# Chunked finish, router and dispatch with fixed expert regions, and message weights read from PSUM

## The chip, the cores and the metric

The kernel runs on one core of one Trainium2 chip. The metric is the device time of one execution in microseconds (us). Three executions of the kernel before took 4438.02, 4440.9 and 4441.99 us; their median is 4440.9 us.

## The reference, cut to what matters

A graph layer over N = 6250 nodes with 256 features, in float32. 206,250 edges `(src, dst)` are given.

```
xn = layernorm(x)
# graph attention, 4 heads of 64: per edge a softmax weight over the edges of its row
e   = leaky_relu(h_l[row] + h_r[col], 0.2);  ex = exp(e - segment_max(e)[row])
out = segment_sum(ex / segment_sum(ex)[row] * h[col])
x = x + gnn(xn) + mix(xn)            # mix: linear attention
# experts: layernorm, router, top 2 of 8, each a 256 -> 1024 -> 256 network with exact gelu
u = layernorm(x);  probs = softmax(u @ Wr + br);  two largest, weights normalised
n = layernorm(u);  y_e = gelu((n * ln_g[e] + ln_b[e]) @ W1[e] + b1[e]) @ W2[e] + b2[e]
x = x + sum over the two chosen e of weight * y_e
```

## The kernel before, in words

The nodes are 49 tiles of 128 rows. `X` (49 tiles x 256) and `acc` (49 tiles x 4 heads x 65) stay in SBUF. The program is a row of blocks. A block ends with a barrier of all engines, and then starts the next. Inside a block each engine has its own program, in the order in which it is written, and semaphores bind them; nothing plans or reorders.

**Edges** (the end of `gps_layer_kernel`). The sorted edges are worked off in 113 steps of 16 tiles of 128 edges (4 groups g of 4 tiles). GpSimd gathers 16 tiles of rows from a table in DRAM per step, one indirect DMA per tile (L1055), into a ring of 3 buffers `rows`. ScalarE copies the right logits (`hr_kept`, L1070), TensorE turns them (L1235), VectorE runs two scans for group maxima (L1118, L1121), TensorE turns them back (L1239), VectorE makes logits, ScalarE the exponentials (L1074). Then, per group, VectorE scales two of the four tiles by the edge weight (`messages`, L1186), ScalarE the other two in 8 pieces (L1083), and TensorE sums (L1259). `add_sums` (L1172, L1179) of VectorE adds the sums of the step before into `acc`. `row_masks` (L1106) makes the mask of the next step. The message weight is the 65th column of the same `rows` tile, so both inputs of L1186 lie in SBUF. At the end of the block VectorE divides all of `acc` by the sums of weights and adds it to `X` (L1216 to L1220), in four instructions over 49 tiles.

**Router** (first block of `experts`). VectorE: `bn_stats` of 49 tiles (L1395), `moments`, then per tile u = (x - mean) * rstd (L1414) and `bn_stats` of u (L1416). TensorE turns u (L1497) and multiplies with Wr (L1507); ScalarE copies between (L1365). Then VectorE chooses two experts for all 49 tiles at once (`choose`, arrays of 128 x 392), counts, gets sums over partitions from TensorE (`count_summed`), and makes from the counts of all tokens the slot of each. An expert begins at the slot where the one before it ends, rounded up to a group of 256, so no slot is known before all tokens are counted. SyncE meanwhile fills all of `in_slots` with zeros (8 DMAs) and copies `X` to `sums` (7 DMAs).

**Dispatch** (second block). Per tile, VectorE makes u again (L1543), the slot numbers (L1547), the twice normed row (L1549) and two tags (L1550, L1551); ScalarE doubles the row (L1559); GpSimd writes the rows of the tile to both their slots (L1572), 98 indirect DMAs.

**Experts** (third block). 56 groups of 256 slots; SyncE loads the slots (L1647) and the weights of the group's expert (L1651, L1655), the other engines compute, and GpSimd adds the results into `sums` (L1669). A last block copies `sums` to the output.

Of the kernel before, what the change touches and what calls it, by code (L numbers as in the profile page):

```python
# [4 lines left out]
FP32 = mybir.dt.float32  # L5
# [887 lines left out]
def attention(nc, v):  # L893
# [6 lines left out]
    VT = GT // 2  # L900
# [6 lines left out]
    with ExitStack() as s:  # L907
# [65 lines left out]
        with ExitStack() as s2:  # L973
# [22 lines left out]
            den = sb(s2, "den", [P, NT, HEADS])  # L996
# [5 lines left out]
            ps_sum = pb(s2, "ps_sum", [P, GP, 512])  # L1002
            ps_left = ps_left_bank[:, 0:BT * 3 * HEADS].rearrange("p (t q h) -> p t q h", t=BT, h=HEADS)
# [3 lines left out]
                      "below_made", "extras_made", "exp_made", "acc_cleared", "in_row_turned", "in_row_kept", "messages_made", "last_messages_made", "summed", "row_chain", "delta_made",  # L1007
                      "scale_made", "carried", "part_made", "acc_added", "ready", "finish_chain"])
# [80 lines left out]
            def _(dve):  # L1089
# [91 lines left out]
                def messages(n, u, g):  # L1181
                    heads = heads_of(u)
                    if g == 0:
                        wait(dve, "exp_made", n + 1)
                    t = g * GT
                    dve.tensor_tensor(heads[:, t:t + VT, :, 0:HD], heads[:, t:t + VT, :, 0:HD],  # L1186
                                      heads[:, t:t + VT, :, HD:HP].broadcast_to([P, VT, HEADS, HD]), ALU.mult).then_inc(S["messages_made"], 1)

                def step(i, u):
# [5 lines left out]
                    for g in range(GP):  # L1195
                        if exists(n - 1):
# [16 lines left out]
                c = Chain(dve, S["finish_chain"])  # L1213
                c.straight()
                a4 = acc[:, :, :].rearrange("p t (h c) -> p t h c", h=HEADS)
                c.link(dve.tensor_scalar(den[:], a4[:, :, :, HD], 1e-16, None, ALU.add))  # L1216
                c.link(dve.reciprocal(den[:], den[:]))
                c.link(dve.tensor_tensor(a4[:, :, :, 0:HD], a4[:, :, :, 0:HD], den[:].unsqueeze(3).broadcast_to([P, NT, HEADS, HD]), ALU.mult))
                x4 = X[:, :, :].rearrange("p t (h c) -> p t h c", h=HEADS)
                c.link(dve.tensor_tensor(x4, x4, a4[:, :, :, 0:HD], ALU.add))  # L1220
# [44 lines left out]
def experts(nc, v):  # L1265
    P, N, D, NT, LAST, KC, NE, FH, FC, LN_EPS = (v[k] for k in ("P", "N", "D", "NT", "LAST", "KC", "NE", "FH", "FC", "LN_EPS"))
# [8 lines left out]
    in_slots = nc.dram_tensor("in_slots", [EG * SG, W], FP32).ap()  # L1275
    sums = nc.dram_tensor("sums", [NT * P + SG, D], FP32).ap()

    with ExitStack() as s:
        mean1, rstd1, mean2, rstd2 = (sb(s, n, [P, NT]) for n in ("mean1", "rstd1", "mean2", "rstd2"))
        slot_of = sb(s, "slot_of", [P, NT, 2])  # L1280
        weight = sb(s, "weight", [P, NT, 2])
        expert_of = sb(s, "expert_of", [1, EG], I32)
        gains = sb(s, "gains", [P, 2, NE * KC])
        b1t = sb(s, "b1t", [P, NE * FC])
        b2_all = sb(s, "b2_all", [P, NE * D])
        tokens = sb(s, "tokens", [P, NT])
# [3 lines left out]
        with ExitStack() as s2:  # L1290
            stats = sb(s2, "f_stats", [P, NT, 6])
            tmp, sig = (sb(s2, n, [P, NT]) for n in ("f_tmp", "f_sig"))
            u_tile = sb(s2, "u_tile", [P, 2, D])
# [3 lines left out]
            prob, sel, sel2, rest, pos = (sb(s2, n, [P, NT, NE]) for n in ("prob", "sel", "sel2", "rest", "pos"))  # L1297
            red = sb(s2, "red", [P, NT])
            order = sb(s2, "order", [P, NE])
            tri = sb(s2, "f_tri", [P, P])  # L1300
            count, before, start, groups_f = (sb(s2, n, [P, NE]) for n in ("f_count", "f_before", "f_start", "f_groups"))
            zero8 = sb(s2, "zero8", [P, NE])
            groups_i = sb(s2, "f_groups_i", [P, NE], I32)
            reached = sb(s2, "f_reached", [1, EG, NE])
            gno = sb(s2, "gno", [1, EG, NE])
            expert_f = sb(s2, "expert_f", [1, EG])
            zero = sb(s2, "zero", [P, 14, W])
            gb_rows = sb(s2, "gb_rows", [NE * KC, 2, P])
            b1_rows = sb(s2, "b1_rows", [NE * FC, P])
            ps_u = [pb(s2, f"ps_u{i}", [P, 512]) for i in range(2)]  # L1310
# [3 lines left out]
            names = ("f_loaded", "zeroed", "slots_cleared", "f_chain", "f_moments", "f_sigma", "u_made", "u_turned", "ut_kept", "logits_done",  # L1314
                     "logits_kept", "logits_shifted", "prob_made", "counted", "count_summed", "weights_turned")
            S = {n: sem(n) for n in names}
            block = s2.enter_context(nc.Block())
            FILL = 14 * P

            @block.sync  # L1320
            def _(sp):
# [8 lines left out]
                sp.wait_ge(S["zeroed"], 1)  # L1330
                rows = in_slots.shape[0]
                assert rows % P == 0
                n = 0
                for r in range(0, rows, FILL):
                    m = min(FILL, rows - r)
                    sp.dma_start(in_slots[r:r + m, :].rearrange("(p t) c -> p t c", p=P), zero[:, 0:m // P, :]).then_inc(S["slots_cleared"], 16)
                    n += 16
                sp.dma_start(sums[NT * P:NT * P + SG, :].rearrange("(p t) c -> p t c", p=P), zero[:, 0:ST, 0:D]).then_inc(S["slots_cleared"], 16)
                for t0 in range(0, NT, 7):
                    sp.dma_start(sums[t0 * P:(t0 + 7) * P, :].rearrange("(t p) c -> p t c", p=P), X[:, t0:t0 + 7, :]).then_inc(S["slots_cleared"], 16)  # L1340
                sp.wait_ge(S["slots_cleared"], n + 16 * (1 + NT // 7))

            @block.gpsimd
            def _(pool):
                pool.memset(zero[:], 0.0).then_inc(S["zeroed"], 1)
                pool.iota(order[:], pattern=[[-1, NE]], base=NE, channel_multiplier=0, allow_small_or_imprecise_dtypes=True).then_inc(S["zeroed"], 1)
                pool.iota(gno[:], pattern=[[1, EG], [0, NE]], base=0, channel_multiplier=0, allow_small_or_imprecise_dtypes=True).then_inc(S["zeroed"], 1)
                pool.memset(zero8[:], 0.0).then_inc(S["zeroed"], 1)
                pool.iota(tokens[:], pattern=[[P, NT]], base=1, channel_multiplier=1, allow_small_or_imprecise_dtypes=True)
                pool.iota(nobody[:], pattern=[[P, ST]], base=NT * P + 1, channel_multiplier=1, allow_small_or_imprecise_dtypes=True)  # L1350

            @block.scalar
            def _(act):
                def sigma(n):
                    act.wait_ge(S["f_moments"], n)
                    act.activation(sig[:], tmp[:], ACT.Sqrt).then_inc(S["f_sigma"], 1)

                sigma(1)

                def tile(i, u):  # L1360
                    t = i * 2 + u
                    act.wait_ge(S["u_turned"], t + 1)
                    if not isinstance(i, int) or i > 0:
                        act.wait_ge(S["logits_done"], t - 1)
                    act.activation(ut[:, u, :, :], ps_u[u][:, 0:D].rearrange("p (k c) -> p k c", k=KC), ACT.Copy).then_inc(S["ut_kept"], 1)  # L1365

                def pair(i):
                    tile(i, 0)
                    tile(i, 1)
# [493 lines left out]
```

## Time and profile before

| | |
|---|---|
| median of three executions | 4440.9 us |
| profiled execution, its own time | 4436.94 us |
| its span | 4435.1 us |
| granted TensorE clock, mean | 0.785 of full speed |
| VectorE busy | 3134.4 us (71%) |
| TensorE matmul busy | 2538.2 us (57%) |
| GpSimd busy | 2086.3 us (47%) |
| ScalarE busy | 1938.8 us (44%) |

The span is the stretch from the first to the last instruction of the profiled execution. Busy shares are means over blocks that are bound in different ways, so the table alone does not say what bounds any of them; the views by stretch and in order of time do.

### The profile page before, as it was taken

The page shows a single profiled execution, that of the slowest core. Times are in us where ns is not written, and L with a number is a line of the kernel's source. Part 1 is how long each engine was busy: PE and PEld are TensorE (multiplying, and loading weights), DVE is VectorE, ACT ScalarE, POOL GpSimd, SP SyncE. Part 2 cuts the span into 40 slices and gives each one's busy share as a digit, 9 for nine tenths or more (in the row PEclk, how much of TensorE's full clock was granted, in tenths as well). Part 3 has the DMA queues.
Part 4 walks back from the last instruction along what each step waited for, and adds up shares of the span by engine and source line. Part 5 has one row for each costly group of instructions (what it writes and reads, how often), then busy time and mean ns, then how long its engine had stood idle before and what let it go on. Part 6 is the DMA issues. An engine that isn't in the chain of part 4 may idle for free. (4 is left out here: it accounts for less than half of the span.)

```text
span 4435.1 us, 69317 instructions
## 1 busy us (share of the span) xinstructions
PE 2538.2 (57%) x15043; PEld 2007.4 (45%) x15043; DVE 3134.4 (71%) x8106; ACT 1938.8 (44%) x5940; POOL 2086.3 (47%) x2037
## 2 busy tenths in 40 slices
PE   0011156444666666666665666666663506999996
PEld 0011134322444444444444444444442506999996
DVE  7999977655666666666666666666667746888885
ACT  3000022243545545554544554554552114777774
POOL 0000000006777777777777777777773072222222
PEclk9975578676877787777777778777876557999998
DMA  2000000004444444444444444444442425777775
GB/s 73 0 0 0 1 32 28 11 13 145 129 132 128 128 133 128 128 133 128 127 131 129 128 131 130 128 127 133 128 128 66 186 103 176 211 212 210 210 210 168
DMA packets 257405, 514.65 MB, mean 116 GB/s; under 512 B 57277, under 2 KB 163591, under 8 KB 255569
## 3 DMA queue, kind: packets, MB, share of 16 engines
q0 software_dynamic: 107616, 268.44, 22.6%
q1 hardware_dynamic: 140784, 234.70, 16.5%
q10 hardware_dynamic: 8960, 11.04, 0.7%
q8 instruction: 13, 0.21, 0.0%
q14 instruction: 32, 0.25, 0.0%
HBM read 452.74 MB, written 66.75 MB: 117 GB/s over the span
## 5 line engine op out<-in xcount | busy, mean ns | idle before, releaser
L1055 POOL DMA_INDIRECT rows<-table,indices x1808 | 1803.3, 997 | 1558.4 <-DMA indices<-columns 1010.2
L1259 PE MATMUL ps_sum<-rows,keys 128*128 128x265 f32 x3616 | 1109.7, 458 | 252.4 <-ACT rows L1083 248.9
L1259 PEld LDWEIGHTS ps_sum<-rows,keys 128*128 128x128 f32 x3616 | 774.6, 225 | 489.4 <-ACT rows L1083 215.5
L1083 ACT ACTIVATE rows<-rows 128x64 f32<-128x64 f32 x3616 | 908.2, 338 | 0.0
L1118 DVE TENSOR_TENSOR_SCAN ps_hr<-lane_breaks,ps_hr 16x512 f32<-16x512 f32 x113 | 137.5, 1217 | 467.0 <-PE ps_hr L1235 462.5
L1179 DVE SCALAR_TENSOR_TENSOR acc<-acc,scale,part 128x65 f32 x1808 | 399.0, 283 | 66.5 <-DVE part L1172 17.8
L1669 POOL DMA_INDIRECT sums<-acc,token_i x112 | 179.4, 1601 | 551.8 <-DVE acc L1744 525.0
L1247 PE MATMUL ps_turned<-identb,in_row_t 128*128 128x128 bf16 x1808 | 228.5, 267 | 293.4 <-DVE rows L1141 212.4
L1079 ACT ACTIVATE keys<-ps_turned 128x512 f32<-128x512 bf16 x452 | 265.5, 587 | 253.3 <-PE ps_turned L1247 253.3
L1172 DVE TENSOR_TENSOR part<-ps_sum,scale 128x260 f32<-128x260 f32 x452 | 193.7, 429 | 240.1 <-issue 238.9
L1817 PE MATMUL ps_y<-w_parts,hid 128*128 128x256 f32 x2688 | 337.3, 285 | 11.2 <-DVE hid L1778 8.2
L1805 PE MATMUL ps_h<-xt,w_parts 128*128 128x256 f32 x2688 | 334.0, 284 | 13.2 <-DVE xt L1766 13.2
L1817 PEld LDWEIGHTS ps_y<-w_parts,hid 128*128 128x128 f32 x2688 | 325.5, 191 | 24.4 <-DVE hid L1778 23.1
L1247 PEld LDWEIGHTS ps_turned<-identb,in_row_t 128*128 128x128 bf16 x1808 | 151.8, 117 | 406.2 <-DVE rows L1141 172.1
L1805 PEld LDWEIGHTS ps_h<-xt,w_parts 128*128 128x128 f32 x2688 | 328.7, 193 | 13.6 <-issue 13.6
L1063 ACT ACTIVATE scale<-delta 128x32 f32<-128x32 f32 x113 | 25.9, 229 | 670.1 <-DVE delta L1161 670.1
L1186 DVE TENSOR_TENSOR rows<-rows 128x512 f32<-128x512 f32 x452 | 309.8, 685 | 0.2 <-ACT rows L1074 0.2
L1706 ACT ACTIVATE acc<-ps_h,b1t 128x256 f32<-128x256 f32 x448 | 211.4, 473 | 179.3 <-PE ps_h L1805 172.4
L1239 PE MATMUL ps_top<-ident,in_group 128*128 128x128 f32 x452 | 103.2, 369 | 306.8 <-DVE in_group L1121 306.8
L1239 PEld LDWEIGHTS ps_top<-ident,in_group 128*128 128x128 f32 x452 | 66.0, 183 | 340.9 <-DVE in_group L1121 340.9
L279 ACT ACTIVATE acc<-ps_across 128x512 f32<-128x512 f32 x14 | 8.4, 598 | 374.6 <-PE ps_across L459 374.6
L1722 DVE TENSOR_TENSOR w_parts<-acc,w_parts 128x1024 fp32r<-128x1024 f32 x112 | 132.2, 1222 | 48.8 <-ACT w_parts L1681 48.8
(334 smaller groups left out, 3939.2 us busy)
## 6 DMA issues: line engine op xcount, KB each, us to landing
acc<-in_L_ffn_W_dram SPq DMA_DIRECT2D x112, 1024.0 KB, 7.2
ranks<-ranks_kept SPq DMA_DIRECT2D x113, 512.0 KB
rows<-table,indices POOLq DMA_INDIRECT x1808
in_slots<-zero SPq DMA_DIRECT2D x8, 1806.0 KB, 19.8
acc<-in_slots SPq DMA_DIRECT2D x56, 258.0 KB
table<-acc ACTq DMA_DIRECT2D x49, 130.0 KB, 1.9
sums<-X SPq DMA_DIRECT2D x7, 896.0 KB, 10.2
X<-in_x_dram SPq DMA_DIRECT2D x6, 1024.0 KB
```

Of the source, the lines that this page charges most:

```text
L1055: pool.indirect_dma_start(rows[:, u, t, 0:TW], None, table, bass.IndirectOffsetOnAxis(indices[:, u, t:t + 1], 0)).then_inc(S[f"gathered{u} ...
L1079: act.activation(in_row[:, g * GT:(g + 1) * GT, :].rearrange("p k r -> p (k r)"), ps_turned[:], ACT.Copy).then_inc(S["in_row_kept"], 1)
L1083: act.activation(heads[:, t, h, 0:HD], heads[:, t, h, 0:HD], ACT.Copy, scale=heads[:, t, h, HD:HP]).then_inc(S["last_messages_made"], 1)
L1172: dve.tensor_tensor(part[:, g % 2], ps_sum[:, g, 0:TW].rearrange("p (h c) -> p h c", h=HEADS), scale[:, 1, :, g:g + 1].broadcast_to([P, HE ...
L1179: dve.scalar_tensor_tensor(a, a, scale[:, 0, h, g:g + 1], part[:, g % 2, h, :], ALU.mult, ALU.add).then_inc(S["acc_added"], 1)
L1186: dve.tensor_tensor(heads[:, t:t + VT, :, 0:HD], heads[:, t:t + VT, :, 0:HD], heads[:, t:t + VT, :, HD:HP].broadcast_to([P, VT, HEADS, HD] ...
L1247: ins = pe.transpose(ps_turned[:, k * P:(k + 1) * P], in_row_t[:, t * P:(t + 1) * P], identb[:])
L1259: ins = pe.matmul(ps_sum[:, g, 0:TW + HEADS + 1], in_row[:, g * GT + k, :], rows[:, u, g * GT + k, 0:TW + HEADS + 1], start=(k == 0), stop ...
L1669: pool.indirect_dma_start(sums, bass.IndirectOffsetOnAxis(token_i[:, u, j:j + 1], 0), slot_out[:, u, j, :], None, compute_op=ALU.add).then ...
L1706: act.activation(hid_full[:, f, :], ps_h[f % HB][:, 0:SG], ACT.Gelu, bias=b1t[:, bass.ds(e * FC + f, 1)]).then_inc(S["gelu_done"], 1)
L1805: ins = pe.matmul(ps_h[f % HB][:, 0:SG], w1_parts[:, u, a, k, f * P:(f + 1) * P], xt[:, u, b, k, :], start=(n == 0 and k == 0), stop=(n == ...
L1817: ins = pe.matmul(ps_y[u][:, j, :], hid[:, a, f, j * P:(j + 1) * P], w2_parts[:, u, b, f, :], start=(f == 0 and n == 0), stop=(f == FC - 1 ...
```

## The change

Edges: at the start of the messages of a step VectorE copies the weights of its half of the tiles (128 x 32) into columns 320 to 351 of the four `ps_sum` banks, which the sums (columns 0 to 264) do not use, then does `add_sums` of group 0, and then multiplies with the weights read from PSUM. The order of group 0 is so: wait for the exponentials, copy, `add_sums(n-1, 0)`, `messages(n, 0)`; it was `add_sums(n-1, 0)`, wait, `messages(n, 0)`. The four finishing instructions leave the block.

Finish, router and dispatch are one block, worked in chunks of 7, 12, 12, 11 and 7 tiles. Each expert gets a fixed region of `in_slots` (51 groups of 256), so the slot of a token is the start of the region plus the running count of its expert, known as soon as its chunk is counted. Not all of `in_slots` is zeroed now, only 256 slots past the end of each expert (8 DMAs after the last chunk) and one zero block. A table `place_of` says which group of the memory a group of work reads.

```diff
+            weights = ps_sum[:, :, 320:320 + VT * HEADS].rearrange("p g (k h) -> p g k h", k=VT)
                     if g == 0:
                         wait(dve, "exp_made", n + 1)
+                        dve.tensor_copy(weights, heads[:, :, :, HD].rearrange("p (g k) h -> p g k h", g=GP)[:, :, 0:VT, :]).then_inc(S["weights_kept"], 1)
+                        if exists(n - 1):
+                            add_sums(n - 1, g)
+                        wait(dve, "weights_kept", n + 1)
                     dve.tensor_tensor(heads[:, t:t + VT, :, 0:HD], heads[:, t:t + VT, :, 0:HD],
-                                      heads[:, t:t + VT, :, HD:HP].broadcast_to([P, VT, HEADS, HD]), ALU.mult).then_inc(S["messages_made"], 1)
+                                      weights[:, g].unsqueeze(3).broadcast_to([P, VT, HEADS, HD]), ALU.mult).then_inc(S["messages_made"], 1)
...
+    CHUNKS = (7, 12, 12, 11, 7)
...
+            # ScalarE
+                sigma(0, var1, sig1, 1)
+                for c in range(len(CHUNKS)):
+                    keep_turned(c)
+                    sigma(c, var2, sig2, 2)
+                    if c + 1 < len(CHUNKS):
+                        sigma(c + 1, var1, sig1, 1)
+                    act.wait_ge(S["logits_shifted"], c + 1)
+                    act.activation(prob[:, tiles(c), :], prob[:, tiles(c), :], ACT.Exp).then_inc(S["prob_made"], 1)
+                    normed_twice(c)
...
+            # VectorE
+                def finished(c):
+                    link(dve.tensor_tensor(a4, a4, den[...] broadcast, ALU.mult))
+                    dve.tensor_tensor(x4, x4, a4, ALU.add).then_inc(S["x_final"], 1)
+                    ... bn_stats of the tiles of the chunk, moments(c, 1, ...)
+                def normed(c):
+                    ... reciprocal, per tile u into acc[:, t, 0:D] and bn_stats of it, moments(c, 2, ...)
...
+                finished(0)
+                normed(0)
+                for c in range(len(CHUNKS)):
+                    if c + 1 < len(CHUNKS):
+                        finished(c + 1)
+                    shifted(c)
+                    routed(c)
+                    placed(c)
+                    if c + 1 < len(CHUNKS):
+                        normed(c + 1)
...
+            # GpSimd
+                for c in range(len(CHUNKS)):
+                    pool.wait_ge(S["tagged"], c + 1)
+                    for j in range(CHUNKS[c]):
+                        pool.wait_ge(S["doubled"], 2 * (FIRST[c] + j) + 2)
+                        for n in range(2):
+                            pool.indirect_dma_start(in_slots, ... slot_tile[:, c % 2, j, n:n + 1] ..., v_tile[:, c % 2, j, n, :])
...
+            # SyncE, experts
+                    place = sp.value_load(place_of[0:1, bass.ds(g, 1)], min_val=0, max_val=ZERO_BLOCK)
```

`shifted` adds the bias, takes the maximum off and makes rstd2 and a shift; `routed` is `choose` twice, the counts and the weights; `placed` adds the running counts, scans, and writes the slot numbers and tags of the chunk into one of two buffers (c % 2); `normed_twice` is ScalarE making the twice normed row for both copies, in two activations of 128 x 256 per tile. Both wait, from chunk 2 on, for the dispatch of the chunk two before. The loops over tiles are written out instead of looped.

## Rows read from the trace of the kernel before

**Rows 1.** By stretch: length, busy us of each engine, TensorE clock, DMA share, GB/s.
```profile
1012.00:3397.50 2385.50, 1484.25 (x8136) 1075.09 (x8136) 1538.60 (x5085) 1200.50 (x4408) 1803.29 (x1808) 0.78 0.45 128
3397.50:3428.80 31.30, 0.00 (x0) 0.00 (x0) 28.15 (x4) 0.01 (x1) 0.01 (x1) 0.50 0.00 0
3428.80:3545.30 116.50, 65.91 (x301) 62.45 (x301) 86.50 (x255) 22.40 (x54) 4.32 (x6) 0.50 0.51 194
3545.30:3683.70 138.40, 0.00 (x0) 0.00 (x0) 53.44 (x245) 20.44 (x49) 95.64 (x98) 0.50 0.26 94
```

**Rows 2.** One line's instructions, L1055: ns min/median/max, first and last start.
```profile
L1055 POOL DMA_INDIRECT rows<-table,indices x1808: 949/953/1666, 1012.1 to 3365.1; - x181
  issue: 548.2, 1799
```

**Rows 3.** Order of time, edges, GpSimd and VectorE: start us, us, instruction.
```profile
3357.46 0.88 DVE L1179 SCALAR_TENSOR_TENSOR acc<-acc,scale,part 128x65 f32 x4
3358.08 0.95 POOL L1055 DMA_INDIRECT rows<-table,indices  x1 [0.30 <-issue]
...
3359.34 0.95 POOL L1055 DMA_INDIRECT rows<-table,indices  x1 [0.30 <-issue]
3359.34 0.43 DVE L1172 TENSOR_TENSOR part<-ps_sum,scale 128x260 f32<-128x260 f32 x1 [0.32 <-issue]
...
3360.60 1.64 POOL L1055 DMA_INDIRECT rows<-table,indices  x1 [0.30 <-issue]
3360.71 0.69 DVE L1186 TENSOR_TENSOR rows<-rows 128x512 f32<-128x512 f32 x1
```

**Rows 4.** Who waited for L1070 (`hr_kept`): us, times.
```profile
  PE ps_hr L1235: 37.8, 13
```

**Rows 5.** Order of time, first scan (L1118) of two steps, six steps apart.
```profile
3246.32 1.22 DVE L1118 TENSOR_TENSOR_SCAN ps_hr<-lane_breaks,ps_hr 16x512 f32<-16x512 f32 x1 [4.31 <-PE ps_hr L1235]
...
3369.65 1.22 DVE L1118 TENSOR_TENSOR_SCAN ps_hr<-lane_breaks,ps_hr 16x512 f32<-16x512 f32 x1 [4.99 <-PE ps_hr L1235]
```

**Rows 6.** Order of time, inside one step: the mask and its first reader.
```profile
3363.92 0.74 DVE L1106 TENSOR_SCALAR in_row_t<-ranks,iota_p 128x2048 bf16<-128x2048 bf16 x1
...
3368.24 0.67 PEld L1230 LDWEIGHTS ps_left<-left,in_row_t 128*128 128x128 bf16 x16
```

**Rows 7.** Order of time, VectorE: the finish, and the statistics of 49 tiles.
```profile
3399.27 13.22 DVE L1218 TENSOR_TENSOR acc<-acc,den 128x12544 f32<-128x12544 f32 x1
...
3428.82 16.11 DVE L1395 BATCH_NORM_STATS2 f_stats<-X 128x6 f32<-128x256 f32 x49 [3.07 <-PEq L118]
```

**Rows 8.** Order of time, router: a wide operation, small ones, the count's wait, a table load.
```profile
3428.79 1.28 ACT L1356 ACT_TABLE_LOAD   x1 [38.30 <-PEq L118]
...
3527.58 0.57 DVE L1446 TENSOR_TENSOR sel<-prob,weight 128x392 f32<-128x392 f32 x1
3528.18 0.57 DVE L1447 TENSOR_TENSOR sel<-sel,order 128x392 f32<-128x392 f32 x1
...
3537.26 0.17 DVE L1462 TENSOR_SCALAR f_groups_i<-ps_s 128x8 int32<-128x8 f32 x1 [1.19 <-PE ps_s L1519]
3537.47 0.17 DVE L1463 TENSOR_SCALAR f_groups_i<-f_groups_i 128x8 int32<-128x8 int32 x1
```

**Rows 9.** Order of time, TensorE turning two tiles of u in turn.
```profile
3450.65 0.68 PE L1497 MATMUL ps_u<-ident,u_tile 128*128 128x128 f32 x2
...
3451.93 0.69 PE L1497 MATMUL ps_u<-ident,u_tile 128*128 128x128 f32 x2
```

**Rows 10.** One line's instructions, L1572, and the first load of experts after it.
```profile
L1572 POOL DMA_INDIRECT in_slots<-d_v,d_slot x98: 965/969/1101, 3547.3 to 3671.5; - x98
...
3683.66 0.37 SPq L1647 DMA_DIRECT2D acc<-in_slots  x1
```

**Rows 11.** Order of time, dispatch: ScalarE's copy of a row of 256.
```profile
3656.82 0.42 ACT L1559 ACTIVATE d_v<-d_v 128x256 f32<-128x256 f32 x1 [2.15 <-DVE d_v L1549]
```

More of the change, by code:

```diff
@@ L1338, in _ @@
[L1338 to L1341, printed above, removed]
+                cleared = S["slots_cleared"]
+                sp.wait_ge(S["constants_ready"], 7)
@@ L1343, in _ @@
+                sp.wait_ge(S["ends_made"], 1)
+                for e in range(NE):
+                    end = sp.value_load(ends_i[0:1, e:e + 1], min_val=e * RB * SG, max_val=e * RB * SG + NT * P)
+                    sp.dma_start(in_slots[bass.ds(end, SG), :].rearrange("(p t) c -> p t c", p=P), zero[:]).then_inc(cleared, 16)
+                sp.wait_ge(cleared, 16 * (2 + len(CHUNKS) + NE))
             @block.gpsimd
             def _(pool):
-                pool.memset(zero[:], 0.0).then_inc(S["zeroed"], 1)
@@ L1352, in _ @@
+                for u in range(2):
+                    pool.wait_ge(S[f"dispatched{u}"], uses(len(CHUNKS) + (len(CHUNKS) + u) % 2))
             @block.scalar
             def _(act):
[L1354 to L1365, printed above, removed]
@@ new lines, in normed, with u @@
+                def normed(c):
+                    dve.wait_ge(S["f_sigma1"], c + 1)
+                    link(dve.reciprocal(rstd1[:, tiles(c)], sig1[:, tiles(c)]))
+                    def u(t):
+                        dve.tensor_scalar(acc[:, t, 0:D], X[:, t, :], mean1[:, t:t + 1], rstd1[:, t:t + 1], ALU.subtract, ALU.mult).then_inc(S["u_made"], 1)
+                    u(FIRST[c])
+                    for t in range(FIRST[c], FIRST[c + 1]):
+                        if t + 1 < FIRST[c + 1]:
+                            u(t + 1)
+                        dve.wait_ge(S["u_made"], t + 1)
+                        last = tick(dve.bn_stats(stats[:, 1, t, :], acc[:, t, 0:D]))
+                    need(last)
+                    moments(c, 2, mean2, rstd2, var2)
@@ new lines, in choose @@
+                def choose(c, values, n):
+                    T = CHUNKS[c]
+                    top, one = weight[:, tiles(c), n], chosen[:, n, 0:T, :]
+                    orders = order[:].unsqueeze(1).broadcast_to([P, T, NE])
+                    link(dve.tensor_reduce(top, values, AX, ALU.max))
+                    link(dve.tensor_tensor(one, values, each(top, c), ALU.is_equal))
+                    link(dve.tensor_tensor(one, one, orders, ALU.mult))
+                    link(dve.tensor_reduce(red[:, 0:T], one, AX, ALU.max))
+                    link(dve.tensor_tensor(one, each(red[:, 0:T], c), orders, ALU.is_equal))
```

390 lines of the change are left out of this document (183 added, 207 removed).

## The prediction, written before the changed kernel ran

> **What bounds the kernel now.** I first read the busy time by stretch [rows 1]. Four stretches matter: edges, finish, router, dispatch. The edges take 2385.5 us and no engine fills them. GpSimd is the busiest, with 1803 us, and the rows of its gather show more: its only idle time is 0.30 us between two issues, 548.2 us in 1799 cases, and it never waits for a buffer [rows 2]. So it sets the pace: (3365.1 - 1012.1) / 1807 x 16 = 20.83 us per step of 16 gathers. A gather takes 953 ns in the median and 1666 at most; the mean of 1803.3 / 1808 = 997 puts 80 us of excess into the stretch. In the order of time the excess has a cause: the gather of 3360.60 takes 1.64 us, 0.69 more than the median, and 0.11 us after its start L1186 begins, which takes 0.69 us; the gather that begins together with L1172, which reads PSUM and SBUF, takes 0.95 [rows 3]. I read this as an exclusive hold: while a tensor_tensor with both inputs in SBUF runs, GpSimd cannot do what it does at the start of a gather.
>
> But the consumers of the gathers are nearly as slow. TensorE waited for `hr_kept`, ScalarE's first work on gathered rows, only 37.8 us in total [rows 4], and the six steps from scan 3246.32 to scan 3369.65 took 123.33 / 6 = 20.56 us each [rows 5]. So the edges are bound by two loops 0.27 us apart.
>
> Finish, router and dispatch are a chain: VectorE alone (28.15 of 31.30 us), VectorE with small work of TensorE, then 98 indirect DMAs of GpSimd from 3547.3 to 3671.5, 1.28 us apart, with VectorE mostly waiting [rows 1, 10]. GpSimd does nothing of weight in the router's 116.5 us.
>
> **Edges, part by part.** *Weights in PSUM.* L1186 then has one input in SBUF, as L1172 has. I expect gathers at 953 ns and a GpSimd pace of 16 x (0.953 + 0.30) = 20.05 us. GpSimd then runs ahead and the consumers' loop takes over with 20.56 us: 112 x (20.83 - 20.56) = 30 us less. The ends are 0 (consumers unchanged by an earlier gather) and 112 x (20.83 - 20.05) = 87 us (they follow all the way). I take 30; the wait of 37.8 us is the row nearest to it [rows 4]. Late then is TensorE, whose four groups of sums stand ahead of turning `hr_kept`.
>
> *The copy.* 32 elements cost about 0.2 us by the 0.17 us of an 8-element operation [rows 8]. `add_sums` of group 0 now queues behind the wait for the exponentials, and behind it all further VectorE work of the step. VectorE waits 4.99 us before the next scan, and its mask of 3363.92 is ready 3.6 us before TensorE's first use at 3368.24 [rows 5, 6]. I take 0; with that cover gone it would be 113 x 0.25 = 28 us. Reading PSUM: L1172 needs 0.43 us for 260 elements and L1186 0.69 for 512; less 1/0.96 ns per element (13.22 us for 12544 [rows 7]) that leaves 0.16 and 0.15, so I take no longer message.
>
> The Trainium skill (VectorE: DVE Perf Modes, section "The TRN2 errata") gives a VectorE operation from PSUM a fixed cost of 120 cycles against 58 from SBUF. An estimate by this page is 62 / 0.96 = 65 ns per message, 113 x 4 x 0.065 = 29 us of VectorE time, which speaks against the change. The trace shows no such difference, and by the page too it would fall into the 4.99 us.
>
> **The joined block.** Zero is the end of the edges. Before, the first load of experts comes at 3683.66 - 3397.50 = 286.2 us. Unit costs of VectorE: an operation on n elements that waits for the one before follows it after 0.2 + n / 960 us (0.60 for 392, 0.21 for 8 [rows 8]); a tile of bn_stats 16.11 / 49 = 0.33 [rows 7], and I price u, also of 256 elements, the same.
> - Change of block 31.30 - 28.15 = 3.1. Sums of weights, reciprocal and small tables 2.5 (28.15 - 2 x 13.22 = 1.7 for the first two).
> - `finished` of T tiles: two operations of 0.2 + 0.267 T, T x 0.33, moments 1.2 and links: 1.8 + 0.863 T, so 7.8, 12.2, 12.2, 11.3, 7.8.
> - `normed`: 1.7 + 0.66 T, so 6.3, 9.6, 9.6, 9.0, 6.3, and 0.5 for the first square root.
> - Router part of a chunk (16 + 12 linked operations on 56 to 96 elements at 0.21 to 0.3, 0.65 for the exponential, 0.6 of the count's 1.19 wait [rows 8]): 8.3 to 8.9. Five of them are 43 us; before, the same part took 22.
>
> Chunk 0 is tagged at 3.1 + 2.5 + 7.8 + 6.8 + 12.2 + 8.3 = 40.7. Chunk 1 follows after 9.6 + 12.2 + 8.9 = 30.6, at 71.3, chunk 2 at 101, chunk 3 at 128, chunk 4 at 147.
>
> GpSimd: chunk 0 takes 14 x 1.28 = 17.9 us [rows 10]. The hold of rows 3 comes back here, longer. The two tensor_tensor of `finished` have both inputs in SBUF and run 3.2 us each for 12 tiles. A GpSimd operation under way ends, the next is held, so each costs its length less half a period, 2.6 us: 5.2 for chunk 0, which ends at 64 and leaves GpSimd idle until 71.3. From there 84 x 1.28 = 107.5 us, with 4.7 of hold from `finished(3)` and 2.5 from `finished(4)`: 186. It stays behind VectorE (chunk 1 done at 107 against 101, chunk 2 at 140 against 128, chunk 3 at 168 against 147), so it bounds the rest, and two buffers suffice. From the last start to the first load of experts 3683.66 - 3671.5 = 12.2 us pass [rows 10], as now; a second register load of SyncE adds 0.7 (0 to 2, the 12.2 holding several such). First load at 186 - 1.3 + 12.2 + 0.7 = 197.6, instead of 286.2: 88.6 us less. Bounds of the hold are 0 and 13 us, of VectorE's chunks 10% either way, which moves chunk 1 by 7.
>
> The rule of the Trainium skill (SBUF - State Buffer, section "Who interferes with whom") is that a VectorE instruction with two SBUF inputs contends with a GpSimd instruction that reads SBUF, and one with at most one such input, outside the two-port modes, does not. By this rule the 7 us of hold stay in the sum and the router's 0.3 us operations would add to it; without the rule the first load comes at 190. The trace agrees for L1186 and for L1172.
>
> *What is hidden.* ScalarE's two activations per tile at 0.42 [rows 11] are 10 us for 12 tiles, before tiles are turned at 1.3 us each [rows 9], 16 us: 27 against 30 us of VectorE between the same points for chunks 1 and 2. For chunks 3 and 4 VectorE waits 1 and 5 us, already in 128 and 147, under GpSimd's cover. Nine more table loads of 1.28 us [rows 8] lie in ScalarE's waits; with no cover, 11 us of VectorE, of which 3 reach chunk 1. The zeroing after the last chunk starts at about 148 and has until 186. The 14 MB of zeros that go away cost nothing now. The experts do the same 56 groups: 0.
>
> **Sum.** The profiled execution took 4436.94 us. 4436.9 - 30 - 88.6 = 4318.3; the median lies 4.0 above that execution, so about **4322 us**.
>
> **The rivals.**
> 1. *The consumers do not gain.* The wait of 37.8 us may be harmless, or the copy may eat what it gives. For it: TensorE waited for gathered rows in only 13 of 113 steps. Against it: GpSimd's 20.83 is the mean of all steps, and six in a row took 20.56. 4322 + 30 = 4352, with the copy on the path 4380.
> 2. *The consumers follow GpSimd* to 20.05: 4322 - 57 = 4265. Against it: the near tie of rows 4 and 5.
> 3. *VectorE bounds the joined block*, its linked operations or its waits for ScalarE costing 30% more: chunk 4 at 190, the end at 190 + 18 + 11.6 = 220: 4322 + 22 = 4344.
> 4. *VectorE becomes the loop of the edges* and the kernel slower: if a message with a weight from PSUM took 2.0 us instead of 0.69, four of them add 5.3 and the copy 0.2, past the 3.6 us of cover at the mask by 1.9: 113 x 1.9 = 215 us, 4322 + 30 + 215 = 4567. It decides from a loss of 0.8 us per step (88.6 / 113), a message of 1.7 us. L1172 speaks against it.
> 5. *The hold does not go*, since something other than the second SBUF input makes it. The time is that of rival 1; the gather rows tell them apart.
>
> **How the numbers follow.** Forecast 0.57, rival 1 with 5 0.20, rival 3 0.10, rival 2 0.08, rival 4 0.02, other 0.03. The forecast's own range is 4322 with 10 to 15 us each for edges and block, 4300 to 4345. With rivals 1 and 3 taken in, and part of the way to 2, the range is 4288 to 4366. The measurement can tell 0.2%, 9 us, from no change. Faster 0.97, same 0.01, slower 0.02.
>
> **What would show it.** Gathers of L1055 with a mean near 955 ns and GpSimd waiting for a buffer; scans 20.5 us apart without steps of over 22; messages at 0.69 us; the dispatch starting 40 us after the edges and taking some 145, with one gap after the first 14; operations of 3 to 4 us among the dispatches beside `finished`. It is wrong if gathers still average 990, if scans stay at 20.8, or if GpSimd waits for tags in chunks 2 to 4.

## The result

Four executions took 4368.78 to 4370.56 us, median **4368.95**, beside 4441.02 for the kernel before: a ratio of 0.9842 [0.9826, 0.9858]. The kernel is faster, by 72 us or 1.6%, where 119 us were forecast, and 4368.95 lies 3 us outside the range. The profiled execution took 4368.78 us, its span 4367.0.

The same stretches as in [rows 1], the joined block in place of three (length, busy us of each engine, TensorE clock, DMA share, GB/s):

```profile
1012.00:3422.10 2410.10, 1502.28 (x8136) 1091.96 (x8136) 1584.24 (x5197) 1194.65 (x4408) 1748.56 (x1808) 0.77 0.44 127
3422.10:3616.40 194.30, 66.50 (x317) 63.06 (x317) 125.61 (x402) 82.28 (x172) 107.54 (x105) 0.50 0.35 120
3616.40:4367.00 750.60, 686.88 (x5600) 673.20 (x5600) 609.51 (x952) 510.22 (x953) 179.37 (x112) 0.96 0.71 204
```

The edges are 2410.1 us long, 24.6 **longer** than 2385.5. The block is 194.3 us to the first load of experts, 91.9 shorter than 286.2. What follows took 751.4 before and 750.6 now. So the miss is in the edges. Between the profiled execution (4368.78 us) and the one that was forecast (4318.3) it is 50.5 us: 54.6 in the edges, where 30 were forecast as a gain and 24.6 came as a loss, less 3.3 that the block and 0.8 that the experts gave beyond the forecast. Between the medians it is 47, as the 4.0 us that were added for the median did not come.

Two sizes in the description of the change are to be read otherwise. The copied weights take eight columns, 320 to 327, in each of the four `ps_sum` banks (`320 + VT * HEADS`, with 2 x 4), and the region of an expert is 26 groups of 256 slots (`NT * P // SG + 2`), not 51.

The gathers did what was forecast all the same. One line's instructions (ns min/median/max, first and last start; idle us and times):

```profile
L1055 POOL DMA_INDIRECT rows<-table,indices x1808: 947/953/1454, 1012.3 to 3375.2; - x181
  DMA indices<-columns: 1055.9, 52
  issue: 567.4, 1756
```

The mean is 1748.56 / 1808 = 967 ns instead of 997, the longest 1454 instead of 1666, and GpSimd stands still 52 times for something else than the next issue (the first of these is the 1012.3 us ahead of the first gather, the other 51 are some 44 us together). It runs ahead of the consumers, and the edges are longer although their former bound is faster. So the consumers became slower.

One step in order of time, messages' part (start us, us, instruction, idle before and what ended it):

```profile
3353.05 1.22 DVE L1118 TENSOR_TENSOR_SCAN ps_hr<-lane_breaks,ps_hr 16x512 f32<-16x512 f32 x1 [2.94 <-PE ps_hr L1231]
...
3358.13 0.32 ACT L1074 ACTIVATE rows<-below 128x64 f32<-128x64 f32 x1 [1.14 <-DVE below L1140]
...
3358.48 0.22 DVE L1185 COPY ps_sum<-rows 128x32 f32<-128x32 f32 x1 [0.23 <-ACT rows L1074]
...
3359.31 0.43 DVE L1172 TENSOR_TENSOR part<-ps_sum,scale 128x260 f32<-128x260 f32 x1 [0.60 <-issue]
...
3360.69 0.68 DVE L1190 TENSOR_TENSOR rows<-rows,ps_sum 128x512 f32<-128x512 f32 x1
3360.80 0.95 POOL L1055 DMA_INDIRECT rows<-table,indices  x1 [0.30 <-issue]
...
3361.72 3.49 PE L1255 MATMUL ps_sum<-rows,keys 128*128 128x265 f32 x8 [1.51 <-ACT rows L1083]
```

Two things are to be seen. The gather of 3360.80 starts 0.11 us after the message and takes 0.95; before, one that started 0.11 us ahead of the message took 1.64 [rows 3]. And between the copy, done at 3358.70, and L1172 at 3359.31 VectorE stands idle for 0.60 us, for nothing that the profile names ("issue"). Ahead of L1172 the program of VectorE reads `b`, the row of `acc` that L1179 adds to, from memory into a register (`block_number`). The kernel before has the same idle time in front of its L1172:

```profile
3207.44 0.24 DVE L1141 TENSOR_TENSOR rows<-top,last_of 128x80 f32<-128x80 f32 x1
3208.27 0.43 DVE L1172 TENSOR_TENSOR part<-ps_sum,scale 128x260 f32<-128x260 f32 x1 [0.59 <-issue]
3208.85 0.88 DVE L1179 SCALAR_TENSOR_TENSOR acc<-acc,scale,part 128x65 f32 x4 [0.16 <-DVE part L1172]
```

But there it runs beside ScalarE's exponentials (L1074), for which `add_sums` did not wait; now it stands behind the wait for them. In the median L1172 starts 0.45 us after the exponentials end in the kernel before, and 0.94 us after them in the changed one.

The block, GpSimd's dispatch:

```profile
3462.82 1.02 POOL L1379 DMA_INDIRECT in_slots<-d_v,d_slot  x1 [35.63 <-ACT d_v L1404]
...
3470.51 0.97 POOL L1379 DMA_INDIRECT in_slots<-d_v,d_slot  x1 [0.30 <-issue]
3471.79 3.37 POOL L1379 DMA_INDIRECT in_slots<-d_v,d_slot  x1 [0.30 <-issue]
3475.46 3.08 POOL L1379 DMA_INDIRECT in_slots<-d_v,d_slot  x1 [0.30 <-issue]
...
3492.44 0.97 POOL L1379 DMA_INDIRECT in_slots<-d_v,d_slot  x1 [7.54 <-ACT d_v L1404]
...
3501.41 3.18 POOL L1379 DMA_INDIRECT in_slots<-d_v,d_slot  x1 [0.30 <-issue]
...
3529.80 1.91 POOL L1379 DMA_INDIRECT in_slots<-d_v,d_slot  x1 [0.30 <-issue]
```

and VectorE beside its first long pair, which is `finished(2)`:

```profile
3470.95 3.35 DVE L1437 TENSOR_TENSOR acc<-acc,den 128x3072 f32<-128x3072 f32 x1
3474.34 3.36 DVE L1438 TENSOR_TENSOR X<-X,acc 128x3072 f32<-128x3072 f32 x1
```

The dispatch starts 40.7 us after the edges, has one gap of weight (7.54 us, after the first 14 writes), and slows down only beside the tensor_tensor of `finished`: 3.37 and 3.08 us against 0.97.

### The profile page after: what moved, and what is told of

Its sections match the earlier page's. It is cut to its first block and busy times, and to the rows that moved or that the text cites. A ratio compares the mean times of both kernels' runs of the same rounds, so it can differ in the third digit from the quotient of the medians.

```text
span 4367.0 us, 68614 instructions
## 1 busy us (share of the span) xinstructions
PE 2556.3 (59%) x15059; PEld 2023.8 (46%) x15059; DVE 3137.8 (72%) x8116; ACT 1972.0 (45%) x6009; POOL 2039.2 (47%) x2038
## 5 line engine op out<-in xcount | busy, mean ns | idle before, releaser
L1055 POOL DMA_INDIRECT rows<-table,indices x1808 | 1748.6, 967 | 1623.3 <-DMA indices<-columns 1055.9
L1255 PE MATMUL ps_sum<-rows,keys 128*128 128x265 f32 x3616 | 1135.1, 466 | 268.1 <-ACT rows L1083 231.3
L1255 PEld LDWEIGHTS ps_sum<-rows,keys 128*128 128x128 f32 x3616 | 790.0, 230 | 506.1 <-ACT rows L1083 227.4
L1179 DVE SCALAR_TENSOR_TENSOR acc<-acc,scale,part 128x65 f32 x1808 | 401.7, 283 | 68.9 <-DVE part L1172 17.9
L1118 DVE TENSOR_TENSOR_SCAN ps_hr<-lane_breaks,ps_hr 16x512 f32<-16x512 f32 x113 | 137.5, 1217 | 410.2 <-PE ps_hr L1231 410.2
L1243 PE MATMUL ps_turned<-identb,in_row_t 128*128 128x128 bf16 x1808 | 237.6, 274 | 299.1 <-DVE rows L1141 218.2
L1172 DVE TENSOR_TENSOR part<-ps_sum,scale 128x260 f32<-128x260 f32 x452 | 193.8, 429 | 236.1 <-issue 234.7
L1190 DVE TENSOR_TENSOR rows<-rows,ps_sum 128x512 f32<-128x512 f32 x452 | 308.3, 682 | 0.0
```

The lines of the kernel that those rows point to most:

```text
L1055: pool.indirect_dma_start(rows[:, u, t, 0:TW], None, table, bass.IndirectOffsetOnAxis(indices[:, u, t:t + 1], 0)).then_inc(S[f"gathered{u} ...
L1172: dve.tensor_tensor(part[:, g % 2], ps_sum[:, g, 0:TW].rearrange("p (h c) -> p h c", h=HEADS), scale[:, 1, :, g:g + 1].broadcast_to([P, HE ...
L1179: dve.scalar_tensor_tensor(a, a, scale[:, 0, h, g:g + 1], part[:, g % 2, h, :], ALU.mult, ALU.add).then_inc(S["acc_added"], 1)
L1243: ins = pe.transpose(ps_turned[:, k * P:(k + 1) * P], in_row_t[:, t * P:(t + 1) * P], identb[:])
L1255: ins = pe.matmul(ps_sum[:, g, 0:TW + HEADS + 1], in_row[:, g * GT + k, :], rows[:, u, g * GT + k, 0:TW + HEADS + 1], start=(k == 0), stop ...
```

## The experiments

The expectations weigh three theories. The *hold theory* is that of the prediction: a message with two inputs in SBUF delays the gathers. *Theory D* says that the late first message of VectorE is what costs. *Theory C* says that the consumers' loop takes 21 us whatever that message does, once the gathers don't pace it.

Each median is compared with the kernel before in its own job (4445.69, 4440.63 and 4441.29 us for the three). Names: the *load* is the register read of `block_number` for group 0; the *turn* of the first masks is TensorE's work before ScalarE can make the keys of group 0.

### Each half alone

`e1_block_only` keeps the joined block and has the edges of before; `e2_edges_only` keeps the new edges and has the finish, router and dispatch of before.

> The joined block alone; in the edges the weights stay in SBUF and the order of group 0 is as before. Both theories: the edges are those of before (scans 20.83 us apart, gathers 997 ns in the mean), and the block gives what the trace of after shows, (3683.7 - 3397.5) - 194.2 = 92 us. 4441 - 92 = 4349 us. That would make the PSUM half of the change slower by 20 us. If the halves were not independent (the shorter edges block or the chunks shifting something in the edges), it would be off by more than 5 us.

> The PSUM half alone, finish, router and dispatch as before. Both theories: the scans of after (21.04 us apart instead of 20.83), 112 x 0.21 = 24 us more: 4465 us. If it comes out at 4441 or under, the 24 us come from the halves together.

Measured: the block alone 4354.55 us, 0.9794 [0.9777, 0.981], which is 91 us faster; the edges alone 4462.23 us, 1.0036 [1.0024, 1.0049], 16.5 us **slower** where 24 were forecast. The two add up to 75, near the 72 of the whole. The loss is made by the edit of the edges itself, without the block.

### Is it the copy, its place in PSUM, or the order?

`e4_copy_in_sbuf` keeps copy and order and puts the weights into SBUF:

```diff
-            weights = ps_sum[:, :, 320:320 + VT * HEADS].rearrange(...)
+            weights = sb(s2, "weights_s", [P, GP, VT, HEADS])[:, :, :, :]
```

> As after in order, copy and waits, but the copied weights lie in SBUF, so a message has two SBUF inputs again. Hold theory: gathers go back to a mean near 997 ns with cases of 1.2 to 1.66 us, and GpSimd again never waits. Theory D: the late first message is there too, so the time is not under 4369; the two losses add only where the gather is late, 4369 to 4385. If the gathers stay at 967 ns, it was not the second SBUF input that held them but the order.

`e3_act_weights` takes the copy from VectorE. ScalarE writes the weights to PSUM with a second exponential, and `add_sums` stands ahead of the wait for the exponentials again, but behind one for the weights:

```diff
+ (ScalarE)         act.activation(weights, below[...][:, :, 0:VT, :], ACT.Exp).then_inc(S["weights_kept"], 1)
- (VectorE)         dve.tensor_copy(weights, heads[...]).then_inc(S["weights_kept"], 1)
...
+                        if g == 0:
+                            wait(dve, "weights_kept", n + 1)
+                            dve.sem_inc(waits_passed, 1)
                         if exists(n - 1):
                             add_sums(n - 1, g)
```

> Both halves, but ScalarE writes the 128 x 32 weights into PSUM with a second exponential ahead of its own, in the half microsecond in which it waits for TensorE anyway; VectorE has no copy and does add_sums of group 0 where before did it. Theory D (the delay of VectorE's first message by 0.46 us holds TensorE's first sum up by 0.24 us and is what costs): the first message ends 7.96 us after the scan again, the first sum starts at 8.53 instead of 8.77, and a step takes at least 0.24 us less than 21.04: 4369 - 27 = 4342 us or less, down to 4315 if the 20.56 of my prediction holds. Theory C (the consumers' loop takes 21.04 us once it is not paced by the gather, whatever VectorE's first message does; TensorE's low clock sets it): 4369 us.

Measured: 4371.64 us, 0.9833 [0.9817, 0.9849], for e4, and 4369.7 us, 0.983 [0.9814, 0.9847], for e3. Neither can be told from the changed kernel. In e4 the hold is back and nothing is lost by it:

```profile
L1055 POOL DMA_INDIRECT rows<-table,indices x1808 | 1808.0, 1000 | 1564.8 <-DMA indices<-columns 1018.8
```

(busy us, mean ns, idle us before). A thousand ns per gather instead of 967 and no more time: as long as the consumers are late, the gain for GpSimd is worth nothing. e3 was no test of the order: in its trace the first message still ends 8.40 us after the scan, because the wait that I put in for the weights again came ahead of the load. It does say that the copy as such isn't what costs.

### The load, and the copy by itself

`e5_act_weights_early` is e3 with the wait behind the load. `e7_two_more_copies` is the changed kernel with two more copies of the same size ahead of the one it has.

```diff
 (e5, in add_sums)   b = block_number(m)
                     ...
+                    if g == 0 and not (isinstance(n, int) and n == NP - 1):
+                        wait(dve, "weights_kept", n + 2)
                     dve.tensor_tensor(part[:, g % 2], ps_sum[:, g, 0:TW]...
```

```diff
 (e7)                wait(dve, "exp_made", n + 1)
+                    dve.tensor_copy(spare[:, 0], heads[:, 0:GP * VT, :, HD])
+                    dve.tensor_copy(spare[:, 1], heads[:, 0:GP * VT, :, HD])
                     dve.tensor_copy(weights, ...)
```

> As e3 (ScalarE writes the weights into PSUM, VectorE has no copy), but VectorE loads the register of add_sums before it waits for the weights, so that its first message is back at about 7.96 us after the scan; in e3 it still ended at 8.40, since the wait stood ahead of that load. Theory D (the late first message costs): TensorE's first sum starts at 8.55 instead of 8.77, steps are 0.2 us shorter or more, 4369 - 25 = 4344 us or less. Theory C (once the gather is early a step of the consumers takes 21.0 us whatever the first message does, with TensorE's low clock in it): 4365 to 4370 us.

> After, with two more copies of 128 x 32 on VectorE ahead of add_sums of group 0 (nobody reads what they write), so the first message ends some 0.2 to 0.4 us later still. Theory D: every further 0.1 us of the first message is 0.1 us on the step, 112 x 0.2 to 0.4: 4390 to 4414 us. Theory C: the first message has become the last input of the first sum already in after, so here too the sum moves, but steps follow it only as TensorE's clock lets them: 4369 to 4385 us. A time of 4369 would say that VectorE is not on the path at all.

Measured: e5 4308.88 us, 0.9704 [0.9688, 0.972]; e7 4370.77 us, 0.9845 [0.9828, 0.9861]. Two more copies cost nothing. The trace has them so:

```profile
3355.24 0.19 DVE L1186 COPY spare<-rows 128x32 f32<-128x32 f32 x1 [0.23 <-ACT rows L1075]
3355.34 0.19 DVE L1187 COPY spare<-rows 128x32 f32<-128x32 f32 x1
3355.45 0.20 DVE L1188 COPY ps_sum<-rows 128x32 f32<-128x32 f32 x1
3356.06 0.43 DVE L1173 TENSOR_TENSOR part<-ps_sum,scale 128x260 f32<-128x260 f32 x1 [0.41 <-issue]
```

L1173 follows 0.82 us after the first of three copies, as L1172 followed 0.83 us after the only one (3358.48 to 3359.31). The first message ends no later either (8.43 us after the scan, 8.42 in the changed kernel), so the run does not decide between D and C, which both had it later. What it suggests is that the copies lie under the load, and that the load takes the time.

`e9_load_first` is the smallest edit that tests this: the changed kernel, copy, order and PSUM kept, with the load alone ahead of the wait.

```diff
 (messages)          if g == 0:
+                        if exists(n - 1):
+                            b = block_number((n - 1) * GP)
                         wait(dve, "exp_made", n + 1)
                         dve.tensor_copy(weights, ...)
                         if exists(n - 1):
-                            add_sums(n - 1, g)
+                            add_sums(n - 1, g, b)
```

> After with one thing moved: the register load of add_sums of group 0 (which row of acc) stands ahead of the wait for the exponentials instead of behind it; the copy to PSUM stays on VectorE. Theory D': not the copy but this load, which now has to wait behind the exponentials, makes the first message late; e7 with two more copies left the first part at 6.78 us after the scan, so copies are covered by the load. Then the first part ends at 6.35 to 6.55 us, the first message at 8.0 to 8.2, and the time comes near the 4309 us of e5: 4305 to 4335. Rival: the copy and its wait themselves cost it: 4365 to 4370.

Measured: 4308.51 us, 0.9702 [0.9686, 0.9718], 60 us under the changed kernel, for the place of one register read. In order of time:

```profile
3311.81 1.22 DVE L1118 TENSOR_TENSOR_SCAN ps_hr<-lane_breaks,ps_hr 16x512 f32<-16x512 f32 x1 [3.58 <-PE ps_hr L1234]
...
3317.05 0.22 DVE L1188 COPY ps_sum<-rows 128x32 f32<-128x32 f32 x1 [0.28 <-ACT rows L1074]
3317.18 0.42 DVE L1173 TENSOR_TENSOR part<-ps_sum,scale 128x260 f32<-128x260 f32 x1
...
3318.54 0.68 DVE L1193 TENSOR_TENSOR rows<-rows,ps_sum 128x512 f32<-128x512 f32 x1
...
3320.28 2.11 PE L1258 MATMUL ps_sum<-rows,keys 128*128 128x265 f32 x4 [1.49 <-DVE part L1173]
```

The copy is still there, and L1173 starts 0.13 us after it instead of 0.83, with no idle "issue". In e5 and e9 the load stands ahead of the wait, without and with a copy on VectorE, and both take 4309 us: the place of the load is the cause, and theory C is out. Beside `e1_block_only`, each by its ratio, the new edges are now worth 41 us (0.9702 against 0.9794), where 30 were forecast.

### What the PSUM read is worth once nothing hides it

`e12_act_weights_sbuf` is e5 with the weights in SBUF (the edit of e4).

> e5 (4308.9 us, steps of 20.50 us) with the weights of ScalarE in SBUF instead of PSUM: same engines, same order, same waits; only the second input of the messages lies elsewhere. Hold theory: gathers average 997 ns again, GpSimd needs 20.8 us per step and sets the pace: 112 x 0.33 = 37 us over e5, 4346, at most the 4354 of e1. If the hold costs nothing, 4309. The difference is what the PSUM input by itself is worth when nothing else is late.

Measured: 4346.64 us, 0.9786 [0.9769, 0.9802], against 0.9704 for e5. The gathers of e12, then of e5:

```profile
L1055 POOL DMA_INDIRECT rows<-table,indices x1808 | 1804.8, 998 | 1559.0 <-DMA indices<-columns 1011.7
```

```profile
L1055 POOL DMA_INDIRECT rows<-table,indices x1808 | 1740.8, 963 | 1569.1 <-DMA indices<-columns 1020.7
```

So the second SBUF input costs 35 ns per gather in the mean, 64 us of GpSimd's time, and 38 us of the kernel, where the load is in time; where it is late (e4 beside the changed kernel) it costs nothing that can be measured. The PSUM read was worth something, and a delay of 0.47 us in another place hid it.

### Can TensorE's first sum come earlier still?

`e6_turn_early` lets TensorE turn the masks of group 0 ahead of the group maxima, and ScalarE keep them ahead of its exponentials; all else as changed. `e8_turn_early_sbuf` does it without any copy and with the old order, weights read in place from SBUF. `e10_act_turn_early` is e5 with it, and `e11_message_between` is e10 with the message of every group put between L1172 and the four additions of `add_sums`.

```diff
 (e6, TensorE)       turn the masks of group 0
                     wait(pe, "in_group_made", n + 1) ... ps_top
 (e11, VectorE)      dve.tensor_tensor(part ...)
+                    messages(n, u, g)
                     four scalar_tensor_tensor into acc
```

> After, but TensorE turns the mask of group 0 right after hr_kept, in the 2.7 us in which it waits for the scans, and ScalarE copies it ahead of the exponentials. It needs nothing that comes later. Both theories: ScalarE's first pieces start right after the exponentials, 1 us earlier, and TensorE's first sum with them, except that the first message (8.42) is now last: with D the step can shorten by no more than 0.3 us, from 8.77 to about 8.5: 4369 - 34 = 4335 us. If later groups (bound by ScalarE and TensorE) give back the whole microsecond, 112 x 1.0 = 112 us and 4257; the gather (20.1 us per step without the hold) allows 0.9 us per step.

> The same edit on e1, so with the weights in SBUF and the order of group 0 as before. The consumers can now be faster than the gather. Hold theory: gathers of 997 ns set the pace, 20.8 us per step, and the time stays near 4350 us, 4345 to 4355, so that e6 is the faster of the two if its consumers get under 20.8. If it falls with e6 or below it, the hold costs nothing even here.

> e5 and the early turn of e6 together. In e6 the late first message (8.41) hid the gain of ScalarE's earlier pieces (7.46 instead of 8.43); here the message ends at 7.96, so TensorE's first sum can start at 8.3 instead of 8.49 (as in e8). Theory D: 0.2 us per step or somewhat more, 4309 - 22 = 4287 us, the gather allowing 20.1 us per step. Theory C (TensorE's clock alone): unchanged, 4309.

> As e10, and for every group the message stands between the part (PSUM x scale) and the four additions into acc instead of behind them, so the first message ends some 0.9 us earlier, at about 7.1 us. Theory D: the first sum then waits for ScalarE's pieces (7.46) and starts at 7.6, up to 0.7 us earlier; GpSimd with 20.1 us per step becomes the bound: 112 x (20.3 - 20.1) = 22 us under e10, about 4265. Theory C: no change against e10.

Measured: e6 4368.26, 0.9842 [0.9825, 0.9858]; e8 4338.15, 0.9771 [0.9755, 0.9788]; e10 4308.05, 0.9701 [0.9685, 0.9717]; e11 4306.72, 0.9698 [0.9682, 0.9715]. The median times after the scan, over all steps of each trace, with the means between scans:

| us after the scan | part ends | message 0 ends | first sum starts | scan to scan |
|---|---|---|---|---|
| before | 6.31 | 7.96 | 8.53 | 20.83 |
| changed | 6.78 | 8.42 | 8.77 | 21.05 |
| e3 | 6.76 | 8.40 | 8.75 | 21.02 |
| e6 | 6.78 | 8.41 | 8.77 | 21.04 |
| e8 | 6.31 | 7.95 | 8.30 | 20.75 |
| e12 | 6.34 | 7.98 | 8.51 | 20.86 |
| e9 | 6.32 | 7.96 | 8.46 | 20.51 |
| e10 | 6.33 | 7.97 | 8.32 | 20.50 |
| e11 | 6.34 | 6.93 | 7.69 | 20.47 |

All four missed their forecasts. In e6 (forecast 4335) ScalarE's pieces are ready 7.46 us after the scan and the first sum still starts at 8.77: it now waits for VectorE's message, so earlier work elsewhere gives nothing. e8 (forecast 4345 to 4355) is some 10 us faster than e1 by its ratio, but the two intervals overlap; its gathers average 991 ns. e10 (forecast 4287) and e11 (forecast 4265) can't be told from e9. In e11 the first sum is 0.8 us earlier than in e9, and the fourth group of sums starts at 17.32 us in both. The gathers leave e11 next to nothing: a step's 16 take 16 x (0.974 + 0.30) = 20.4 us of the 20.47, and ScalarE waits for gathered rows before every `hr_kept`, where in the changed kernel it waited twice:

```profile
  DMA rows<-table,indices: 184.3, 113
...
  PE ps_hr L1238: 21.5, 3
```

The second line is what TensorE waited for `hr_kept` in turn, and some 20 us of it are the start of the pipeline. TensorE itself takes longer in e11 (below). Which of the two uses up the 0.8 us is open.

e5, e9, e10 and e11 beat both kernels by the same amount within their spread; e9 is the smallest edit.

## Why the prediction was wrong in the edges and right in the block

**The step that failed** is the one headed "The copy": the copy and the changed order were priced at 0, for cover of 3.6 us at the mask and 4.99 us before the scan, 28 us if the cover went. The copy was sized rightly (0.22 us) and costs nothing, as e7 and e9 show, but not by the cover that the step names: in the changed kernel it lies beside the load, and in e9, with the copy ahead of it, the first part ends when it did before (6.32 and 6.31). What the step left out is that `add_sums` is not only VectorE's arithmetic. The working counted what is queued behind the wait on VectorE as instructions with rows; the register load has no row, only the idle "issue" ahead of L1172, which stands in [rows 3] as 0.32 us for a later group and is 0.59 us at 3208.27 for group 0. Moved behind the wait it can no longer run beside the exponentials, and L1172 ends 0.47 us later (6.78 against 6.31).

The cover was also measured at the wrong reader. Mask and scan have room; the first message has little. TensorE started its first sum at 8.53 before, 0.57 us after the message was ready, since ScalarE's pieces came last. Where the message comes last, the sum starts 0.35 us behind it (changed kernel, e8 and e10 in the table), so its slack was only about 0.22 us. With the message at 8.42 the sum starts at 8.77. Of the 0.47 us, 0.24 reach TensorE, and a step becomes 0.22 longer than before.

**Why that costs 60 us and not 35.** Against e9 the first sum is 0.31 us late in the median (8.77 against 8.46), 35 us in 113 steps, but the step is 0.54 longer (21.05 against 20.51), 61 us. The means over all steps, which add up, show where the rest arises: 0.21 us late at the first sum (8.75 against 8.54), 0.33 at the end of its group (12.47 against 12.14), 0.45 at the start of the third group (15.46 against 15.01), 0.52 at the fourth (17.93 against 17.41), 0.54 at the next scan. The way on from the first group is in the order of time: TensorE turns the masks of the third group behind the first group's sums, and ScalarE waits for them before it makes the third group's pieces. In the step shown above:

```profile
3365.48 0.60 ACT L1079 ACTIVATE keys<-ps_turned 128x512 f32<-128x512 bf16 x1 [1.63 <-PE ps_turned L1243]
```

Why the lateness grows on this way is not shown. The granted clock suggests itself, since the same 72 matmuls keep TensorE busy for 1.3 us longer in one step than in another, at a lower clock (two steps of the changed kernel, then one of e9; columns as above):

```profile
3206.24:3226.79 20.55, 12.55 (x72) 9.16 (x72) 13.91 (x47) 10.54 (x39) 15.67 (x17) 0.83 0.45 128
3247.56:3269.42 21.86, 13.88 (x72) 10.14 (x72) 13.99 (x46) 10.65 (x39) 16.56 (x18) 0.77 0.48 139
```

```profile
3209.68:3229.98 20.30, 12.68 (x72) 9.26 (x72) 13.97 (x46) 10.54 (x39) 15.58 (x16) 0.83 0.43 128
```

But the clock alone doesn't carry it. Steps with a mean clock of 0.80 to 0.85 take 20.61 us in the changed kernel (28 steps) and 20.38 in e9 (70), those of 0.75 to 0.80 take 21.17 (81) and 20.69 (40): at about the same clock the changed kernel is still 0.23 and 0.48 longer. And over the whole loop, from the first to the last scan, neither the clock nor TensorE's busy time puts the kernels in order; in turn the changed kernel, e6, e9 and e11:

```profile
1036.30:3394.00 2357.70, 1489.01 (x8064) 1082.68 (x8064) 1553.69 (x5125) 1182.52 (x4368) 1730.06 (x1790) 0.77 0.45 128
```

```profile
1036.00:3392.80 2356.80, 1439.23 (x8067) 1073.87 (x8064) 1555.21 (x5126) 1188.95 (x4368) 1734.12 (x1790) 0.78 0.45 128
```

```profile
1035.50:3332.40 2296.90, 1443.79 (x8064) 1051.51 (x8064) 1548.89 (x5125) 1180.60 (x4368) 1743.97 (x1790) 0.80 0.46 132
```

```profile
1036.90:3329.60 2292.70, 1507.94 (x8067) 1118.25 (x8064) 1505.48 (x5014) 1225.04 (x4480) 1743.31 (x1790) 0.75 0.46 131
```

e6 keeps TensorE busy no longer than e9 and is as slow as the changed kernel; e11 has the lowest clock and the shortest loop. So the place of the load is shown to cost 60 us; how 0.2 to 0.3 us at the first sum become 0.54 stays open.

**A wait mis-sized.** "What bounds the kernel now" read the 37.8 us of [rows 4] as TensorE waiting for gathered rows 13 times. The first of these is the start of the pipeline. Up to 1045 us, in which one step begins, the kernel before has

```profile
  ACT hr_kept L1070: 20.1, 1
```

and in the changed kernel, whose gathers run ahead, what L1070 waited for and who waited for it is little else:

```profile
  DMA rows<-table,indices: 87.4, 2
...
  PE ps_hr L1231: 20.7, 2
```

Only about 18 us were waits in the running loop. The conclusion, that the two loops were near each other, still held: e12 beside e5 shows 38 us to be had and e9 runs 20.51 us per step, where six steps of [rows 5] had given 20.56.

**Right: the hold.** L1186 with two SBUF inputs was what delayed the gathers. e9, e5 and the changed kernel have means of 975, 963 and 967 ns, e12 and e4 998 and 1000, and the place of the 128 x 32 weights is the only difference between e5 and e12. Forecast were 953. The rule of the Trainium skill (SBUF - State Buffer, section "Who interferes with whom"), that a VectorE instruction with two SBUF inputs contends with a GpSimd instruction that reads SBUF, agrees with this pair. For short instructions the rows show less of it: four L1179 with `acc` and `part` in SBUF ran from 3357.46 while the gather of 3358.08 took 0.95 us [rows 3], and of the 11 writes of the dispatch that started during a short two-input operation of the router the longest took 1.04 us, against 0.97.

**Right: the message and the PSUM price.** A message takes 683 ns in the median with a weight from PSUM (685 before), so rival 4, the kernel being slower for it, was out. The 65 ns more that were estimated by the Trainium skill (VectorE: DVE Perf Modes, section "The TRN2 errata") are not in this row.

**Right: the block.** Times after the end of the edges (3422.1):

| | forecast | measured |
|---|---|---|
| chunk 0 tagged, dispatch starts | 40.7 | 39.6, 40.7 |
| chunks 1 to 4 tagged | 71.3, 101, 128, 147 | 69.3, 98.1, 124.6, 144.9 |
| chunk 1 dispatched from | 71.3 | 70.3 |
| hold: chunks 0, 1, 2 | 5.2, 4.7, 2.5 | 4.5, 4.2, 1.7 |
| last write starts | 184.7 | 182.1 |
| first load of experts | 197.6 | 194.3 |

Most of the 3.3 us are VectorE's chunk 1, 1.0 us earlier when it is dispatched, 1.3 of shorter holds in chunks 1 and 2, and the load following the last write by 12.2 us, not 12.9. VectorE waited for TensorE's logits 7.9 us in two times (forecast 1 and 5), under GpSimd's cover. Rival 3, VectorE as the bound of the block, didn't come: GpSimd stays behind it from chunk 1 on.

**Of the rivals**, rival 1 was the nearest at 4352. The time lies between it and its form "with the copy on the path", 4380. Its outcome came, the consumers not gaining, but it named the copy or a harmless wait, and neither was the cause. Rival 2 (4265) was out of reach: with gathers of 974 ns in the mean instead of 953, as in e11, GpSimd needs 20.4 us per step and not 20.05, and e11 takes 4306.7. Rival 5 is out by the gather rows.

## What to carry to other kernels

When a wait is put ahead of a stretch of code, list what the engine's sequencer does in that stretch too, the register reads for dynamic addresses above all; they have no row of their own and show only as idle "issue" before their user. Keep them ahead of the wait. And measure the slack of a delay at the first reader of each thing that is delayed, here a message with some 0.22 us of slack ahead of its sum, not at the engine's longest idle time.

## What the runs showed of the hardware

- A register read behind a semaphore wait cost VectorE 0.46 us per step (message at 8.42 against 7.96 us), and two extra copies of 0.19 us beside it were free.
- 0.31 us of lateness at TensorE's first sum (medians) went with 0.54 us per step. The mean granted clock of the loop doesn't order the kernels: 0.80 in e9, 0.77 in the changed kernel, but 0.75 in e11, whose loop is the shortest.
- The hold of an indirect DMA lasted until the tensor_tensor ended: the write of 3471.79 started 0.84 us after L1437 and ended 0.86 us after L1437's end, 3.37 us instead of 0.97. The write of 3470.51, under way for 0.44 us when L1437 started, took 0.97; the gather of 3360.60, under way for 0.11 us, was held [rows 3].
